# Seven of 49 destination blocks of a graph sum taken from gathered rows instead of count matrices

### Which function is being tuned?

```python
h = feats * rsqrt(deg_out)[:, None]
m = segment_sum(h[src], dst, n) * rsqrt(deg_in)[:, None]
x = m @ W_gc + b_gc + feats @ W_res + b_res
y = x + moe_top2(x)          # 64 experts, 256 -> 512 -> 256
z = (y - mean(y, 0)) * rsqrt(var(y, 0) + eps) * gamma + beta
out = layernorm(feats + z)
```

### Which lines change?

Blocks are taken in super-steps of six. In each of seven super-steps after the first, one block (k*6+4) isn't summed by counts. Its edges, read from the sorted list, are taken as 36 chunks of 128; for each chunk GpSimd gathers 128 rows of 2 KB from a copy of `parts` in DRAM (`ptab`, newly written), VectorE writes a 128x128 f32 one-hot matrix of the destinations, and TensorE multiplies them into a PSUM bank of its own. These 36 sums are spread over five dense blocks. There are four row buffers and three one-hot buffers. The first super-step has six dense blocks, and one dense block is left at the end: 42 in all. A test decides whether each chosen block's edges fit in its 36 chunks; if not, the general path runs. To make room, `xT`, logits and ranks share one PSUM bank, transposes go one block at a time, `picks` becomes bf16, and several small buffers share memory.

```diff
+    GC, GR, GH = 36, 4, 3
+    NG = (NB - 1) // 6 - 1
+    ND = NB - NG
...
+            for j in range(NPC):
+                sp.wait_ge(split, j + 1)
+                sp.dma_start(blocks(ptab, j * BLK7, BLK7), parts[:, j * BLK7:(j + 1) * BLK7, :].bitcast(F32)).then_inc(table_out, 16)
...
+            def gather_rows(k, odd):
...
+                for c in range(GC):
+                    freed = pool.to_reg(k * GC + (c + 1 - GC))
+                    pool.wait_ge(general_ready, 1)
+                    pool.wait_ge(g_used, freed)
+                    pool.indirect_dma_start(rows_r[:, c % GR, :], None, ptab, bass.IndirectOffsetOnAxis(ap=src_g[:, odd, c:c + 1], axis=0)
+                                            ).then_inc(rows_in[c % GR], 16)
+                    if 12 <= c < 16:
+                        send(k * 3 - 2, side(odd, -2), (c - 12) // 2, c % 2, P)
+                    if 24 <= c < 28:
+                        send(k * 3 - 1, side(odd, -1), (c - 24) // 2, c % 2, P)
+                send_pair(k * 3, side(odd, 0))
...
+            def add_rows(k, c):
...
+                pe.wait_ge(hot_ready, k * GC + (c + 1 - GC))
...
+                pe.wait_ge(rows_in[c % GR], k * (16 * GC // GR) + 16 * (c // GR + 1 - GC // GR))
+                m = pe.matmul(gsum_ps, hot_g[:, c % GH, :], rows_r[:, c % GR, :], start=(c == 0), stop=(c == GC - 1))
+                m.then_inc(g_used, 1)
...
+                    for q in range(5):
+                        add_up(m, h, q, freed)
+                        if pos == 5 and not final:
+                            for c in range(sums_at(5, q), sums_at(5, q + 1)):
+                                add_rows(k + 1, c)
+                        if pos < 4 and not first:
+                            for c in range(sums_at(pos, q), sums_at(pos, q + 1)):
+                                add_rows(k, c)
...
+            def row_hots(k, cs):
+
+                for c in cs:
+                    dve.wait_ge(g_used, k * GC + (c + 2 - GC))
+                    dve.tensor_scalar(hot_g[:, c % GH, :], iota[:, 0:P], rel_g[:, c:c + 1], None, ALU.is_equal).then_inc(hot_ready, 1)
```

More of the change, by code:

```diff
@@ L346, in gnn_kernel @@
             sem("onehot_ready"), sem("built"), sem("evacuated"), sem("summed"), sem("x_made"), [sem("res_in0"), sem("res_in1")])
+        G_ROWS = [NG * 16 * GC // GR if s < GR else 0 for s in range(RING)]
+        table_out, glist_in = sem("table_out"), sem("glist_in")
+        hot_ready, g_used = sem("hot_ready"), sem("g_used")
         x_turned, xT_ready = sem("x_turned"), sem("xT_ready")
@@ L358, in gnn_kernel @@
         y_out = [sem(f"y_out{s}") for s in range(RING)]
-        xg_in = [sem(f"xg_in{s}") for s in range(RING)]
+        rows_in = [sem(f"rows_in{s}") for s in range(RING)]
         w_in = [sem(f"w_in{s}") for s in range(RING)]
@@ L391, in blocks_of, with dense_of, positions, side @@
             return 1 if isinstance(j, int) and j == NPAIR else 2
+        def dense_of(k, pos):
+            return pos if isinstance(k, int) and k == 0 else k * 5 + (1 + min(pos, 4))
+        def positions(first):
+            return range(6) if first else (0, 1, 2, 3, 5)
+        def side(odd, p):
+            return (odd + p) % 2
+        def half_of(k, i, kk, p):
+            s = side(kk, p)
+            return (k * 3 + p - s) // 2 if isinstance(k, int) else i * 3 + (3 * kk + p - s) // 2
+        def sums_at(pos, q):
+            return {5: (0, (0, 0, 2, 2, 2)), 0: (6, (2, 2, 2, 1, 1)), 1: (14, (2, 2, 2, 1, 1)), 2: (22, (2, 2, 1, 1, 1)), 3: (29, (2, 2, 1, 1, 1))}[pos][0] + sum(
+                {5: (0, 0, 2, 2, 2), 0: (2, 2, 2, 1, 1), 1: (2, 2, 2, 1, 1), 2: (2, 2, 1, 1, 1), 3: (2, 2, 1, 1, 1)}[pos][:q])
+        def hots_at(pos, a):
+            first, n = {5: (0, 9), 0: (9, 8), 1: (17, 8), 2: (25, 7), 3: (32, 4)}[pos]
+            return range(first + min(a, n), first + (n if a == 7 else min(a + 1, n)))
         def rows_of(j):
@@ L484, in store_x, with load_edges, superstep @@
                 sp.dma_start(xtab[ds(j * (2 * P), nb * P), :].rearrange("(b p) d -> p b d", p=P), pair_x[s][:, 0:nb, :]).then_inc(x_out[s], 16)
+            def load_edges(k, s):
+                start = sp.value_load(start_g[0:1, ds(k - 1, 1)], min_val=0, max_val=EPAD - GC * P)
+                sp.dma_start(src_g[:, s, :], src_flat[ds(start, GC * P)].rearrange("(p c) -> p c", p=P)).then_inc(glist_in, 16)
+                sp.dma_start(dst_g[:, s, :], dst_flat[ds(start, GC * P)].rearrange("(p c) -> p c", p=P)).then_inc(glist_in, 16)
+            def superstep(k, odd, last):
+                for p in range(3):
+                    s = side(odd, p)
+                    store_x(k * 3 + p, s, 2)
+                    if not last or p == 0:
+                        load_res(k * 3 + (p + 2), s, 2)
+                    elif p == 1:
+                        load_res(k * 3 + (p + 2), s, 1)
+                    if p == 0 and not last:
+                        load_edges(k + 1, (odd + 1) % 2)
+                if not last:
+                    sp.dma_start(rows[:, ds(k * step, step), :], zeros[:, :].unsqueeze(1).to_broadcast([P, step, D])).then_inc(y_zeroed, 16)
             sp.wait_ge(prod_copied, NB + 2)
@@ L489, in _ @@
             sp.wait_ge(consts, 1)
-            ROUNDS, n = NPAIR // 2 - 1, N * 2 // P
-            step = n // ROUNDS
-            rows = ytab[0:n * P, :].rearrange("(r p) d -> p r d", p=P)
[L493 to L498, removed]
+            for j in range(NPC):
+                sp.wait_ge(split, j + 1)
+                sp.dma_start(blocks(ptab, j * BLK7, BLK7), parts[:, j * BLK7:(j + 1) * BLK7, :].bitcast(F32)).then_inc(table_out, 16)
+            n = N * 2 // P
+            step = n // NG
+            rows = ytab[0:n * P, :].rearrange("(r p) d -> p r d", p=P)
+            superstep(0, 0, False)
+            with sp.Fori(0, NG // 2) as i:
+                for kk in (1, 2):
+                    superstep(i * 2 + kk, kk % 2, False)
+            superstep(NG, NG % 2, True)
+            store_x(NPAIR, 0, 1)
+            sp.dma_start(rows[:, NG * step:n, :], zeros[:, :].unsqueeze(1).to_broadcast([P, n - NG * step, D])).then_inc(y_zeroed, 16)
             sp.dma_start(ytab[n * P:2 * N, :], zeros[0:2 * N - n * P, :]).then_inc(y_zeroed, 16)
[L500 to L503, removed]
             def load_weights(e, s):
@@ L627, in _, with send @@
[L627 to L630, removed]
+            def send(j, s, b, c, valid):
+                if (b, c) == (0, 0):
+                    placed = pool.to_reg(j + 1)
+                    pool.wait_ge(lists_out, 16)
+                    pool.wait_ge(slots_ready, placed)
+                pool.indirect_dma_start(lists, bass.IndirectOffsetOnAxis(ap=slot[0:valid, s, b, c:c + 1], axis=0),
+                                        entry[0:valid, s, b, c, :], None, bounds_check=NSLOT - 1, oob_is_err=False
+                                        ).then_inc(list_out[s], 16)
@@ L631, in _ @@
+            send_pair(0, 0)
+            pool.wait_ge(table_out, 16 * NPC)
+            with pool.Fori(0, NG // 2) as i:
+                for kk in (1, 2):
+                    gather_rows(i * 2 + kk, kk % 2)
+            gather_rows(NG, NG % 2)
+            send_pair(NPAIR - 2, NPAIR % 2)
+            send_pair(NPAIR - 1, (NPAIR - 1) % 2)
+            for c in range(2):
+                send(NPAIR, NPAIR % 2, 0, c, TAIL)
             for s in range(RING):
                 pool.dma_start(ytab[2 * N + s:2 * N + s + 1, :], zeros[0:1, :]).then_inc(y_out[s], 16)
-            pool.wait_ge(y_zeroed, 16 * (NPAIR // 2 + 1))
+            pool.wait_ge(y_zeroed, 16 * (NG + 2))
@@ L798, in gate_exp, with superstep @@
                 nc.scalar.activation(egap[:, s, 0:nb], gap[:, s, 0:nb], ACT.Exp).then_inc(egap_ready, 1)
[L800 to L809, removed]
+            def superstep(k, odd, first):
+                for pos in positions(first):
+                    m = dense_of(k, pos)
+                    h = 1 - (pos % 2 if first else side(odd, 1 + min(pos, 4)))
+                    for q in range(4):
+                        if pos == 0 and not first and q in (1, 2):
+                            turn_x(k * 3 - 1, q - 1)
+                        if pos == 1 and not first and q == 1:
+                            gate_exp(k * 3 - 1, side(odd, -1), 2)
+                        if pos == 2 and q in (1, 2):
+                            turn_x(k * 3, q - 1)
+                        if pos == 3 and q == 1:
+                            gate_exp(k * 3, side(odd, 0), 2)
+                        if pos == 5 and q in (0, 1):
+                            turn_x(k * 3 + 1, q)
+                        for i in (2 * q, 2 * q + 1):
+                            evacuate(m + 1, h, i)
+                    if pos == 5:
+                        gate_exp(k * 3 + 1, side(odd, 1), 2)
             with act.If(is_general > 0):
@@ L825, in _ @@
             nc.scalar.preload_act_table(ACT.Exp)
[L826 to L831, removed]
```

(81 more changed lines are left out.)

248 lines of the change are left out of this document (151 added, 97 removed).

### What does the profiler show before the change?

The page is one execution under the profiler, slowest core; times in us unless marked ns, Lnnn a source line. Parts: engine busy times, 40 slices in busy tenths (PEclk is TensorE's granted clock), DMA queues, the critical chain, the costliest instruction groups (busy, mean ns, idle before and its releaser), DMA issues.

```text
span 1641.5 us, 41929 instructions
## 1 busy us (share of the span) xinstructions
PE 1469.4 (90%) x11584; PEld 1244.1 (76%) x11585; DVE 1106.3 (67%) x2606; ACT 696.9 (42%) x1604; POOL 469.0 (29%) x442
## 2 busy tenths in 40 slices
PE   5977858999999999999999995899999999999443
PEld 4866746888888888888888884889888988888342
DVE  7977888788788788788788783344444444444586
ACT  1647765444444444444444441333333333333237
POOL 4346200112112112112112113555555555554000
PEclk9999978999999999999999997899999999999565
DMA  9212110101101101101101203975768757761764
GB/s 301 88 51 59 60 37 1 53 14 39 51 13 39 51 13 39 51 13 42 48 13 45 76 10 97 315 257 181 239 208 262 235 183 255 251 203 56 270 206 157
DMA packets 146062, 188.11 MB, mean 115 GB/s; under 512 B 16084, under 2 KB 114167, under 8 KB 145730
## 3 DMA queue, kind: packets, MB, share of 16 engines
q1 hardware_dynamic: 126002, 150.59, 28.2%
q0 software_dynamic: 18144, 35.99, 7.0%
q10 hardware_dynamic: 1872, 1.02, 0.2%
HBM read 141.42 MB, written 51.21 MB: 117 GB/s over the span
## 4 chain that ended last, share of the span: by engine, by line
PE 80%; DVE 7%; issue 4%; ACT 3%; DVEq 2%; DMA 2%; another core or an unknown queue 1%; POOL 0%; SPq 0%; ACTq 0%; POOLq 0%
PE banks L1055 35%; PE banks L1161 13%; PE banks L1170 12%; PE banks L1043 9%; PE banks L959 4%; PE banks L940 3%; DVE work L1263 3%; PE banks L1147 1%; PE banks L1074 1%; ACT big L899 1%; DMA work<-ytab 1%; DVE big L1673 1%; DVE big L1671 1%; PE banks L1217 1%; DVE y_stats L1667 1%
## 5 line engine op out<-in xcount | busy, mean ns | idle before, releaser
L1055 PE MATMUL banks<-parts_r,counts_r 128*128 128x512 f32 x2401 | 603.8, 401 | 1.0 <-issue 1.0
L1055 PEld LDWEIGHTS banks<-parts_r,counts_r 128*128 128x128 f32 x2401 | 437.2, 189 | 89.2 <-issue 4.1
L789 ACT CAST counts_r<-banks 128x784 fp32r<-128x784 f32 x392 | 301.5, 817 | 427.2 <-PE banks L1043 427.1
L1263 DVE TENSOR_TENSOR work<-edge,iota_two 128x1024 bf16<-128x1024 bf16 (+1 forms) x784 | 434.2, 624 | 31.7 <-PE banks L1043 24.3
L623 POOL DMA_INDIRECT lists<-entry,slot x98 | 119.4, 1218 | 718.8 <-DVEq L1522 645.3
L1161 PE MATMUL banks<-work 128*128 128x128 f32 x1984 | 250.2, 280 | 10.9 <-DVE work L1633 4.3
L1161 PEld LDWEIGHTS banks<-work 128*128 128x128 f32 x1984 | 232.6, 193 | 24.4 <-issue 17.0
L1170 PE MATMUL banks<-big,work 128*128 x992 | 234.7, 380 | 0.7 <-ACT work L859 0.7
L1633 DVE COPY work<-work 128x1024 f32 x125 | 94.0, 752 | 184.0 <-PE banks L1161 114.4
L1043 PEld LDWEIGHTS banks<-work 128*128 128x128 bf16 x3136 | 152.7, 98 | 71.9 <-issue 70.8
L1043 PE MATMUL banks<-work 128*128 128x98 bf16 x3136 | 184.7, 210 | 17.8 <-DVE work L1263 9.0
(11 more groups left out here) (217 smaller groups left out, 1149.3 us busy)
## 6 DMA issues: line engine op xcount, KB each, us to landing
work<-in_L_gnn_w_dram SPq DMA_DIRECT2D x64, 512.0 KB
big<-in_L_gnn_w_dram SPq DMA_DIRECT2D x64, 512.0 KB
ytab<-zeros SPq DMA_DIRECT2D x11, 1024.0 KB
big<-in_L_gnn_b_dram SPq DMA_DIRECT2D x64, 128.0 KB
restab<-big SPq DMA_DIRECT2D x7, 896.0 KB, 4.0
big<-xtab SPq DMA_DIRECT2D x7, 896.0 KB
res_mem<-restab SPq DMA_DIRECT2D x24, 256.0 KB, 2.9
xtab<-pair_mem SPq DMA_DIRECT2D x24, 256.0 KB, 2.2
```

Of the source, the lines that this page charges most:

```text
L789: nc.scalar.copy(counts[h][:, :, i * WB * WN:(i + 1) * WB * WN].rearrange("p b (h w) -> p h b w", h=2), built_ps[i % 2][:, :, 0:WB * WV // ...
L1055: last = pe.matmul(agg_ps[h], counts[h][:, b, :], parts[:, b, :], start=(b == 0), stop=(b == NB - 1))
L1263: return dve.tensor_tensor(hot, digits.rearrange("p (c t) -> p c t", t=2).unsqueeze(2).to_broadcast([P, c, n, 2]), iota_two[:, 0:n, :].uns ...
```

### What were the times without the change?

| | us |
|---|---|
| time, median of three | 1644.8 |
| profiled execution, its time | 1643.29 |
| its span in the trace | 1641.5 |
| TensorE busy (matmul) | 1469.4 |
| VectorE busy | 1106.3 |
| ScalarE busy | 696.9 |
| GpSimd busy | 469.0 |
| mean granted TensorE clock | 0.947 |

### What was predicted before the run?

TensorE was taken to set the pace; 42 us saved on its path in seven gathered blocks, less some 18 us of stall, gave about 24 us net, so 1644.8 becomes 1621 us, range 1601 to 1655 us.

### Did it help?

Run time went up by 2.7%.

The changed kernel takes 1689.28 us (median of nine, 1682.32 to 1695.72) against 1644.42 us before (median of ten): ratio 1.0274, 95% interval 1.0256 to 1.0292. It is slower by 45 us.

A forecast was written before the change was run, and what follows sets the result against it.

The forecast's parts named there:

- the stall from the coupling of the engines: Block loop: TensorE, GpSimd and VectorE closely coupled, costing 1 to 4 us of stall per super-step, some 18 us in all.
- TensorE's work: Block loop: a gathered block swaps 49 sums and 64 builds for 36 sums, saving 6.0 us, 42 us for seven.
- GpSimd has the time: Per super-step: 36 gathers and 12 list stores at 1.55 us each take 74 us of the 86, so they fit.
- a comparison at 0.2 to 0.25 us: VectorE per super-step: 36 comparisons add 8 us, sixteen one-hot operations fewer save 9 us; it stays near 73 busy us.
- The strongest way to the other side: Gathers: 2 KB rows land late or issue at 2.0 us, 96 us per super-step, kernel near 1673 us; slower overall 0.19.
- The table written to DRAM: Start of the block loop: the 12.8 MB table is written behind the first blocks and costs little.

### Why was the prediction wrong?

The main cause: while GpSimd issues indirect transfers, TensorE's semaphore increments come late, and the change has it issue some 48 transfers in 98 us where it issued four in 31 us. ScalarE and VectorE then wait for builds and transposes that are long done, and TensorE in turn for them. With the gathers alone taken away the kernel took 1643.2 us instead of 1689.3, with 53 us less in the block loop, and TensorE's 22.7 us of waits for ScalarE were gone. With the gathers kept but read by nobody the loop stayed at 802 us (801 with the full change), and with their rows cut from 2 KB to 64 bytes at 813 us. These two ran on another chip, where they took 1.029 and 1.030 times the kernel before (the full change: 1.027). The kernel before was 1% slower there, and no trace of it was kept from there, so what speaks most is the work of TensorE in 660 us of the loop: it was busy 604.9 us with the full change, 603.7 and 602.2 us in these two, 633.3 us without the gathers.

- The step that failed is the stall from the coupling of the engines. Predicted: 1 to 4 us per super-step, 18 us in all. It is the 87 us between 713 us, which TensorE's work alone would give, and the 801 us measured. Some 53 us go with the gathers (from 801 to 748 us). The comparisons are worth 21 us of the loop with the gathers there and 26 us without them (16 and 20 us by the medians of the kernels). About 8 us is the new structure. That leaves some 5 us that go only when gathers and comparisons are both taken away: either one hides a part of the other.
- GpSimd has the time. Predicted: 48 transfers at 1.55 us fit. Right as far as it goes: 1.09 us for a gather plus 0.3 us, busy 327 of 660 us, and it mostly waited for TensorE. But the step asked only what the transfers cost GpSimd, and not what they cost others. Already before the change the trace shows it: of 421 increments of TensorE 38 came 0.3 to 1 us late, all near a list store. TensorE was busy all 660 us all the same.
- TensorE's work. Predicted: a gathered block saves 6.0 us, 42 us for seven, so the loop would go from 755 to 713 us. Right to 8 us: with gathers and comparisons both left out, and all row sums kept, the loop took 721 us. That kernel's 1623 us lie near the forecast 1621 us by chance: its loop has hardly any of the 18 us of stall, but with other sums in the seven blocks its expert stage had two rounds more, about 8 us.
- VectorE. Predicted: a comparison at 0.2 to 0.25 us. Measured 0.34 us, 84 us for all 252 instead of some 57. Still VectorE is busy 502 of 660 us. TensorE waits for a comparison for 22.8 us in the loop. That this comes from their place behind other work and from the three buffers is likely, but neither was changed by itself.
- The strongest way to the other side was that rows land late or the issue takes 2 us, with 1673 us. The side was right, and the mechanism not: the issue took 1.09 us, rows landed 3.3 us after its begin, and few sums met them on arrival. The clock did fall in the stalls, as feared: 34 us at 1.2 GHz in the loop against 3.4 us, which costs about half of that, some 15 us, and is contained in the 87 us.
- The table written to DRAM was to cost little. No run took it alone away. The part ahead of the loop grew by 2.3 us, and what it costs in the loop is contained in the 8 us of the new structure.
- Not foreseen: the jump back of the larger loop. TensorE stood still for 3.6 and 3.9 us at the two jumps, and ran at 1.2 GHz for some us behind them. With the loop over super-steps written out, these stops went and the loop was 15 us shorter, of which they are 7.6 us; the rest stays open. The Trainium skill, "Runtime: NRT & Kernel Launch", section "Instruction fetch mechanics", says that a taken branch to code outside the engine's window has to fetch it first; the trace agrees: the jump takes TensorE's sequencer 3.6 and 4.0 us in the larger loop, which fetches instructions all the time, and 0.2 us in the loop before, which fetches none from 372 to 953 us.

Is it the issue of a transfer or its completion that holds up TensorE's increments? The issue alone can. Taken over all eight traces, 393 increments of TensorE fell within 2 us behind the begin of an issue with no packet and no completion of a GpSimd transfer from 1 us before that begin until the increment arrived. Of these 31 came late, by 0.3 to 0.9 us. An example from the full change: an issue begins at 902.34 us, a matmul ends at 903.19, its increment arrives at 903.64, and the first packet starts only at 903.98. The delays over 1 us all have packets or completions of earlier transfers beside them, and what share these have was not told apart. Why an issue holds up an increment stays open.

### What carries over to other kernels?

An engine's free time isn't free for others: before work is put on GpSimd as indirect transfers, count how many it will issue per unit of the tight loop, and look at whether TensorE's increments are late near those it already issues. Smaller rows brought nothing here. Fewer and larger transfers, or transfers that another engine issues, are what one would try first; no run here did. And a loop that grows can cost instruction fetches at its jumps: look at the instruction packets inside the steady loop before and after. A variant that leaves a part out can also change how much work a later stage has, as here the expert stage, so compare the stage that was changed and not the whole time alone.

### What did the runs show of the hardware?

- TensorE's semaphore increments came up to about 5 us after their matmul, only near indirect transfers of GpSimd: none of 333 (kernel before), 453 (gathers left out) and 38 (full change) increments without one near was late by over 0.3 us. VectorE's and ScalarE's increments were never late (none of 781 by over 0.012 us, full change). Waiters then show an unknown releaser, "remote", in a program of one core.
- GpSimd takes as long to issue a gather of 128 rows of 64 bytes as of 2 KB, 1.06 and 1.07 us.
- Writing out a loop made a later loop slower, whose code was the same: there were 59 instruction packets of 8 KB in 400 us of the expert stage where there had been none, and that stage with what follows went from 643 to 685 us. That the packets are the reason is argued from their number. The Trainium skill, "Runtime: NRT & Kernel Launch", section "Instruction fetch mechanics", says that kernels prefer full unrolling where possible; here the loop that was unrolled gained 15 us, the rest lost 41, and the kernel as a whole was 25 us slower, so the measurement decides otherwise for this kernel.
